# One output projection per scan step instead of two, router logits in two halves, and the layer norm chain moved down, in a fused state-space and expert kernel

## The chip, the core and the metric

The kernel runs on one core of a Trainium2 chip. Its engines run side by side and wait for each other through semaphores: TensorE (PE, with its weight loads as PEld), VectorE (DVE), ScalarE (ACT), GpSimd (POOL) and SyncE (SP), which issues most of the DMAs. The metric is the time of one execution on the device in microseconds.

## What is computed

4096 tokens (32 rows of 128) pass through three parts. The first looks up an embedding by bracket depth. The second is a selective state-space layer, and the third a mixture of 8 experts of which each token takes 2. Cut to what matters here:

```python
h = tok(x, level_emb)                            # [32, 128, 256]
# attention part, on layernorm(h)
xz = x @ w_in.T + b_in;  x_ssm, z = split(xz);  z = silu(z)
h_t = exp(A * dt) * h_{t-1} + dt * B * x_ssm     # scan over time, 16 states per channel
y = (sum(h_t * C) + D * x_ssm) * z
pre = y @ w_out.T + b_out + x                    # "projection"
h = h + layernorm(pre) * gamma + beta            # first norm
# expert part, on layernorm(h)                   # second norm
logits = layernorm(h) @ router_w.T               # 8 experts
eid, gate = top_k(softmax(logits), 2)            # "choose"
pos = running count of tokens per expert         # "place": slot of each token in its expert
out = h + sum of gate * (gelu(x @ w1[eid]) @ w2[eid])
```

## The kernel before, in words

A first stage builds tables (to about 45 us). The scan stage follows, and then the expert stage, a loop over tiles of 256 tokens that starts only when every token of the last chunk has been routed.

**Chunks and steps.** The scan stage takes the tokens in 8 chunks of 512. A chunk has 16 scan steps (`g`), each for 16 channels with their states; every engine's program walks through two half steps (`q`, 0 to 31) per scan step. Each engine executes its instructions in the order written, so that an instruction that waits holds all that stand behind it on its engine. A chunk's later work (projection, norms, routing) is done during the next two chunks: an operation at position 43 of chunk `cp` stands in half step 43 - 32 = 11 of chunk `cp + 2`, between the scans of that chunk.

**One scan step on the engines.** PE expands two tables by matmuls against one-hot marks: the input term ("B", `expand_b`, L1545 and L1546) and the decay and output factors ("A", `expand_ac`, L1506 and L1507). It does B one step ahead and A two steps ahead. ACT exponentiates the A product out of PSUM (L804) and copies the output factor (L815). DVE runs the scan (L1152). POOL multiplies by the output factor (L663 and L687; DVE does three of the 16 at L1158). Every second step PE adds up the states over their channels ("sums", `sum_states`, L1564, with a group opening L1557 and L1558). DVE gates the result with `z` (L1167).

**What shares a buffer.** All A products, the C and Z factors (L1516, L1522) and the transposed rows (T, `turn_x2`, L1592) go through one PSUM bank, each after ACT has copied the one before it (`A_ORDER`). B products, logits (L) and counts (N) take turns in two banks (`B_ORDER`): a product waits until what stood two places before it has been read.

**The chain behind the scan.** For each chunk, in four tiles of 128 tokens: PE projects (`project_out`, L1575 and L1577); DVE takes statistics (L1178; it waits for tiles in pairs, since a PSUM bank holds two), aggregates (L1183, L1185), multiplies by gamma (L1206) and hands the variance (L1189) to ACT for a square root (L843); DVE finishes `h` (L1220), and SP stores it. Second norm: statistics, square root (L846), reciprocal (L1233), shift (L1236, which releases ACT); ACT normalises the rows (L853) and makes their f16 high half (L859), DVE the low half (L1240). PE transposes them (T) and multiplies by the router matrix (`logits`, L1600). DVE chooses the experts in 13 small steps (`choose`, L1261 to L1286), PE counts (L1608, L1609), and DVE places the tokens in 12 small steps (`place`, L1294 to L1326). POOL then sends each token's row to its expert by eight indirect DMAs (L693), one in every second step of chunk `cp + 3`. Expert weights are also split during chunks 1 to 6 (L838 on ACT, L1174 on DVE).

Positions of all this are constants at L378 to L409 (`S_` for DVE, `A_` for ACT, `T_` for PE; `L_STEP`, `N_STEP` and `AFTER_A` count whole steps). The two square roots make ACT change its function table and back (`ACT_TABLE_LOAD`).

Of the kernel before, what the change touches and what calls it, by code (L numbers as in the profile page):

```python
# [20 lines left out]
GROUPS = HID // GCH  # L21
CHUNK = 512
NCHUNK = NTOK // CHUNK
TILES = CHUNK // P
# [3 lines left out]
PG = GROUPS // 2  # L28
# [32 lines left out]
def program(nc, x_tok, level_emb, w_inT, b_in, w_dtT, b_dt, a_log, w_BT, b_B, w_CT, b_C, d_skip,  # L61
# [5 lines left out]
    with ctx:  # L67
# [126 lines left out]
        x2T = [x.rearrange("p (j c t) -> p j c t", j=2, c=2) for x in (spare[:, 1536:2048], spare[:, 2048:2560])]  # L194
# [16 lines left out]
        rw = sb("rw", [P, 2, EXPERTS])  # L211
# [119 lines left out]
        def logit_bank(cp):  # L331
            return item_bank("L", cp, 0)[:, 0:TILES * NE].rearrange("p (j e) -> p j e", e=NE)
# [22 lines left out]
        a_ready, a_copied, ca_ready, ca_copied = sem("a_ready"), sem("a_copied"), sem("ca_ready"), sem("ca_copied")  # L355
        b_ready, scan_done, sum_done, v_done = sem("b_ready"), sem("scan_done"), sem("sum_done"), sem("v_done")
# [18 lines left out]
        STEPS = (NCHUNK + 3) * PG  # L375
        NG = NCHUNK * PG
        T_SUM = 4
        L_STEP, N_STEP = 39, 43  # L378
        AFTER_A = (("C", 0, 0), ("Z", 9, 0), ("Z", 15, 1), ("T", 37, 0), ("T", 38, 1))
        AFTER_B = (("L", L_STEP, 0), ("N", N_STEP, 0))  # L380

        def after_decay(n):
# [12 lines left out]
        a_at = {item: k for k, item in enumerate(A_ORDER)}  # L395
# [6 lines left out]
            c, g = divmod(n, PG)  # L402
            return len(group_list) * c + sum(1 for k in group_list if k < g)

        S_GATE, S_STATS1, S_GAMMA, S_H = (23, 7), (12, 13, 14, 15), 16, 23
        S_STATS2, S_NORM2, S_LOW = 25, 32, 43
        S_CHOOSE, S_PLACE = 2 * (L_STEP - PG) + 3, 2 * (N_STEP - PG) + 3
        A_STD1, A_STD2, A_NORM2, A_HIGH = 20, 31, 37, 40
        T_PROJECT, T_BASE = (9, 10, 11, 12), 20  # L409

        EARLY_CHUNKS = 6
        PER_CHUNK = FIRST_LATE * PIECES // EARLY_CHUNKS
# [520 lines left out]
        def _(dve):  # L933
# [201 lines left out]
            for half in range(2):  # L1135
                turned = "p (r m e) -> p m r e"
                cols = slice(half * P, (half + 1) * P)
                last = v.tensor_scalar(small[:, SCB + half * P:SCB + (half + 1) * P].rearrange("p (m r e) -> p m r e", m=4, r=4),
                                       tmps[3][:, cols].rearrange(turned, m=4, r=4), bc_sum, None, ALU.mult)
# [189 lines left out]
            def routing(cp, q, odd):  # L1329

                i = 2 * (q - S_CHOOSE) + odd
                if 0 <= i < CHOOSE_STEPS:
                    choose(cp, i)
                i = 2 * (q - S_PLACE) + odd
                if 0 <= i < PLACE_STEPS:
                    place(cp, i)

            def body(c, main, prev, prev2):
                for q in range(GROUPS):
                    if main and q % 2 == 0:  # L1340
                        scan(c, q // 2)
                    if prev:
                        routing(c - 1, q, 0)
                    if prev2:
                        routing(c - 2, q + GROUPS, 0)
                    if main:
                        if q % 2 == 1 and q // 2 in VEC_EVEN:
                            mul_even(c, q // 2)
                        if q == S_GATE[0]:
                            gate_z(c, 0)  # L1350
                        if not prev:
                            table_op(q)
                        for k, t in enumerate(early_pieces(c)):
                            if q == piece_slot(k):
                                weight_lo(t)
                    if prev2:
                        end_op(c - 2, q + GROUPS)
                    if prev:
                        if q == S_GATE[1]:
                            gate_z(c - 1, 1)  # L1360
                        end_op(c - 1, q)
                        routing(c - 1, q, 1)
                    if prev2:
                        routing(c - 2, q + GROUPS, 1)


            chunks(body)


# [78 lines left out]
        def _(pe):  # L1448
            mm = nc.tensor.matmul
# [74 lines left out]
            def bank_free(kind, n, k):  # L1524

                at = b_at[kind, n, k]
                if at >= 2:
                    kind, n, k = B_ORDER[at - 2]
                    if kind == "B":
                        pe.wait_ge(scan_done, n + 1)  # L1530
                    elif kind == "L":
                        pe.wait_ge(logit_taken, n + 1)
                    else:
                        pe.wait_ge(cnt_taken, n + 1)
# [57 lines left out]
                        last = nc.tensor.transpose(abank[:, at:at + P], rows4[:, 2 * part_ + j, k * P:(k + 1) * P], ident[:, :])  # L1592
                last.then_inc(a_ready, 1)

            def logits(cp):
                bank_free("L", cp, 0)
                pe.wait_ge(a_copied, a_at["T", cp, 1] + 1)
                for j in range(TILES):
                    for k in range(2):
                        last = mm(logit_bank(cp)[:, j, :], x2T[j // 2][:, j % 2, k, :], rw[:, k, :], start=(k == 0), stop=(k == 1))  # L1600
                last.then_inc(b_ready, 1)

            def count_pairs(cp):

# [6 lines left out]
            def body(c, main, prev, prev2):  # L1611
                if prev and not prev2:
                    pe.wait_ge(ld_g, 48)
                for q in range(GROUPS):
                    g, odd = divmod(q, 2)
                    if prev:
                        for j in range(TILES):
                            if q == T_PROJECT[j]:
                                project_out(c - 1, j)
                        if q == T_BASE:  # L1620
                            row_base_terms(c - 1)
                    if odd:
                        continue
                    n_ = PG * c + g
                    sums = main and g >= T_SUM and g % 2 == 0
                    if n_ == 0:
                        expand_ac(0, 0)
                        expand_c(0)
                        expand_ac(0, 1)
                        expand_b(0, 0)  # L1630
                    if sums and c == 0:
                        sum_states(c, (g - T_SUM) // 2)
                    if n_ + 1 < NG:
                        expand_b(*divmod(n_ + 1, PG))
                    if n_ + 2 < NG:
                        expand_ac(*divmod(n_ + 2, PG))
                    for kind, cp, k in after_decay(n_ + 2):
                        if kind == "C":
                            expand_c(cp)
                        elif kind == "Z":  # L1640
                            expand_z(cp, k)
                        else:
                            turn_x2(cp, k)
                    for kind, cp, k in after_input(n_):
                        if kind == "L":
                            logits(cp)
                        else:
                            count_pairs(cp)
                    if sums and c > 0:
                        sum_states(c, (g - T_SUM) // 2)  # L1650
                    if prev and g < T_SUM and g % 2 == 0:
                        sum_states(c - 1, (g + PG - T_SUM) // 2)
# [101 lines left out]
```

## Time and profile before

| what | value |
|---|---|
| time, median of 3 runs | 937.71 us (934.83, 937.71, 937.81) |
| profiled execution | 936.17 us, its span on the core 934.4 us |
| mean granted TensorE clock | 0.818 of full speed |
| busy: PE, DVE, ACT, POOL | 708.9, 583.8, 469.7, 491.0 us |
| scan stage, start of the first to end of the last scan | 45.5 to 503.1 us |
| expert stage, first product to end | 560.6 to 934.4 us |
| chunks 0 to 6, from a chunk's first scan to the next chunk's | 80.85, 43.50, 57.04, 56.53, 55.95, 56.66, 56.18 us |

Times in the views are in microseconds from the start of the span. A row of the timeline tells what an engine did, for how long, and, in brackets, how long the engine stood idle before it and what ended the wait. Chunk 5, from 339.34 to 396.00 us, serves as the example of a chunk in the steady part.

### The profile page before, as it was taken

The numbers are of one execution on the slowest core, as the hardware profiler recorded it, in microseconds if no ns is written. First come the engines' busy times: TensorE is split into PE (matmuls) and PEld (weight loads), VectorE is DVE, ScalarE is ACT, GpSimd is POOL, SyncE is SP. The second block draws the span as 40 slices with busy tenths as digits, with TensorE's granted clock in tenths as the row PEclk, the third lists the DMA queues.
The fourth block names the chain that finished last, engine by engine and source line by source line (L and its number), as shares of the span: only waits on it lengthen the run. The fifth ranks groups of instructions, "written<-read, shape, count | busy, mean of one in ns | idle before, by whom it ended". The sixth has DMA issues, their size and how long they took to land.

```text
span 934.4 us, 17792 instructions
## 1 busy us (share of the span) xinstructions
PE 708.9 (76%) x5348; PEld 457.7 (49%) x5349; DVE 583.8 (62%) x1124; ACT 469.7 (50%) x789; POOL 491.0 (53%) x426
## 2 busy tenths in 40 slices
PE   2244668777858779586786408999999999999993
PEld 1111123232413324132232306888888888888882
DVE  6897879688697976879777542555543333333330
ACT  3233346655455564454643206777765555555550
POOL 3376678755878776787777440223332222233222
PEclk8555578785877867787697657999999999999997
DMA  6999401001111110111001112555553233223311
GB/s 216 302 294 296 114 14 55 24 1 46 46 63 41 38 61 29 63 47 41 17 17 51 55 58 75 137 137 139 150 108 52 48 51 54 46 46 51 51 23 22
DMA packets 63985, 74.30 MB, mean 80 GB/s; under 512 B 5896, under 2 KB 57647, under 8 KB 63665
## 3 DMA queue, kind: packets, MB, share of 16 engines
q1 hardware_dynamic: 51632, 57.90, 21.3%
q0 software_dynamic: 12288, 15.58, 9.7%
q8 instruction: 36, 0.59, 0.3%
q14 instruction: 29, 0.23, 0.1%
HBM read 31.44 MB, written 43.52 MB: 80 GB/s over the span
## 4 chain that ended last, share of the span: by engine, by line
PE 59%; DVE 18%; issue 9%; ACT 8%; DMA 2%; POOL 2%; SPq 0%; POOLq 0%; ACTq 0%; DVEq 0%
PE bank L1687 6%; PE ybank L1564 6%; PE bank L1689 6%; PE bank L1688 6%; DVE weights L1152 5%; PE pre L1575 4%; PE pre L1703 4%; PE pre L1702 4%; PE pre L1704 4%; PE bank L1506 2%; PE ybank L1702 2%; PE ybank L1704 2%; PE ybank L1703 2%; ACT arena L804 2%; PE misc L1671 1%
## 5 line engine op out<-in xcount | busy, mean ns | idle before, releaser
L726 POOL DMA_INDIRECT out<-arena x64 | 103.1, 1611 | 267.8 <-DVE arena L1423 238.5
L687 POOL TENSOR_TENSOR weights<-weights,arena 128x512 f32<-128x512 f32 x128 | 175.5, 1372 | 48.8 <-DVE weights L1158 33.3
L1404 DVE SCALAR_TENSOR_TENSOR arena<-arena 128x512 f16<-128x512 f32 x128 | 88.5, 692 | 98.0 <-ACT arena L912 97.7
L1687 PE MATMUL bank<-arena,weights 128*128 128x256 f16 x512 | 141.1, 276 | 3.4 <-ACT arena L902 3.4
L1688 PE MATMUL bank<-arena,weights 128*128 128x256 f16 x512 | 140.7, 275 | 0.0
L1689 PE MATMUL bank<-arena,weights 128*128 128x256 f16 x512 | 140.2, 274 | 0.0
L908 ACT ACTIVATE arena<-bank 128x512 f32<-128x512 f32 x128 | 76.5, 598 | 122.9 <-PE bank L1689 118.5
L1152 DVE TENSOR_TENSOR_SCAN weights<-arena,bank 128x512 f32<-128x512 f32 x58 | 70.3, 1213 | 67.9 <-issue 39.3
L804 ACT ACTIVATE arena<-bank 128x504 f32<-128x504 f32 x100 | 59.0, 590 | 105.5 <-PE bank L1506 102.6
L1564 PE MATMUL ybank<-weights,sel 128*32 128x512 f32 x512 | 98.5, 856 | 4.0 <-POOL weights L687 4.0
L1506 PE MATMUL bank<-arena 64*128 64x256 f16 x256 | 60.6, 326 | 50.2 <-ACT arena L804 15.6
L663 POOL TENSOR_TENSOR weights<-weights,arena 128x504 f32<-128x504 f32 x55 | 69.1, 1256 | 48.8 <-DVE weights L1152 47.0
L1703 PE MATMUL pre<-weights,arena 128*128 x336 | 91.6, 273 | 0.0
L1704 PE MATMUL pre<-weights,arena 128*128 x336 | 91.6, 273 | 0.0
L1702 PE MATMUL pre<-weights,arena 128*128 x336 | 91.6, 273 | 0.0
L912 ACT ACTIVATE arena<-arena 128x512 f16<-128x512 f32 x128 | 80.7, 630 | 5.0
L1545 PE MATMUL misc<-arena 96*128 96x256 f16 x128 | 40.0, 329 | 34.8 <-DVE weights L1152 34.8
L663 POOL TENSOR_TENSOR weights<-weights 128x504 f32<-128x504 f32 x49 | 55.7, 1137 | 16.8 <-DVE weights L1152 16.5
L1507 PE MATMUL bank<-arena 64*128 64x256 f16 x256 | 61.4, 327 | 0.0
L1506 PEld LDWEIGHTS bank<-arena 64*128 64x128 f16 x256 | 15.0, 99 | 89.7 <-issue 29.9
L1687 PEld LDWEIGHTS bank<-arena,weights 128*128 x512 | 49.8, 97 | 11.0 <-issue 3.8
L1688 PEld LDWEIGHTS bank<-arena,weights 128*128 x512 | 50.5, 99 | 6.8
(265 smaller groups left out, 1615.4 us busy)
## 6 DMA issues: line engine op xcount, KB each, us to landing
dispatch_rows<-weights SPq DMA_DIRECT2D x18, 1192.5 KB, 16.1
arena<-in_w SPq DMA_DIRECT2D x64, 256.0 KB, 3.9
arena<-dispatch_rows SPq DMA_DIRECT2D x33, 265.0 KB, 2.9
out<-rows SPq DMA_DIRECT2D x8, 512.0 KB, 3.4
weights<-in_a_log SPq DMA_DIRECT2D x1, 2048.0 KB, 10.7
weights<-level_scratch SPq DMA_DIRECT2D x1, 1024.0 KB, 5.7
out<-arena POOLq DMA_INDIRECT x64, 3.8
weights<-in_w_inT SPq DMA_DIRECT2D x2, 256.0 KB, 2.9
```

What stands on the lines that cost most here:

```text
L663: g.tensor_tensor(segs(even_part(n_))[:, :, 1:], segs(odd_part(n_))[:, :, 0:SEQ // 2 - 1], segs(caslot(n_))[:, :, 1:], ALU.mult).then_inc( ...
L687: g.tensor_tensor(pair, pair, c_sb[c % 2].unsqueeze(1).to_broadcast([P, 2, PAIRS]), ALU.mult).then_inc(odd_p, 1)
L726: g.indirect_dma_start(out=out, out_offset=bass.IndirectOffsetOnAxis(tok_i[s][:, k:k + 1], 0), in_=y_sb[s][:, k, :], in_offset=None, compu ...
L1152: v.tensor_tensor_scan(odd_part(n_), aslot(n_), item_bank("B", n_, 0)[:, :], 0.0, ALU.mult, ALU.add).then_inc(scan_done, 1)
L1506: a_last = mm(abank[:, half], ac_table[UP, cols], two_marks[:, pairs_of(c)], start=True, stop=True)
L1564: last = mm(ybank[32 * m:32 * m + 32, :], sel[:, blk, :], both_parts(g0 + m // 2, m % 2), start=False, stop=(blk == 3))
L1687: mm(o, wh, x_T[s][:, 0, c, :], start=(c == 0), stop=False)
L1688: mm(o, wh, x_T[s][:, 1, c, :], start=False, stop=False)
L1689: last = mm(o, wl, x_T[s][:, 0, c, :], start=False, stop=(c == 1))
L1702: mm(o, hh, wh, start=(j == 0), stop=False)
L1703: mm(o, hh, wl, start=False, stop=False)
L1704: last = mm(o, hl, wh, start=False, stop=(j == 7))
```

## The change

The four projections of a chunk move from half steps 9, 10, 11 and 12 to 9, 11, 13 and 15, so that one stands in each scan step where two stood before. The first norm's statistics follow (12 to 15 become 12, 14, 16, 18), and everything behind them moves down by three half steps (gamma, square roots, `h`, second statistics, low half). The normalising on ACT and its high half move by two half steps, the transposes by two whole steps, logits by one step, counts by two, choose and place by two and four half steps. Place now ends in the first three half steps of chunk `cp + 3`, so DVE's program gets a third call of `routing`. The logits are issued in two halves, each after the copy of its own two tiles, the second one step later.

```diff
-        L_STEP, N_STEP = 39, 43
-        AFTER_A = (("C", 0, 0), ("Z", 9, 0), ("Z", 15, 1), ("T", 37, 0), ("T", 38, 1))
+        L_STEP, N_STEP = 40, 45
+        AFTER_A = (("C", 0, 0), ("Z", 9, 0), ("Z", 15, 1), ("T", 39, 0), ("T", 40, 1))
...
-        S_GATE, S_STATS1, S_GAMMA, S_H = (23, 7), (12, 13, 14, 15), 16, 23
-        S_STATS2, S_NORM2, S_LOW = 25, 32, 43
+        S_GATE, S_STATS1, S_GAMMA, S_H = (23, 7), (12, 14, 16, 18), 19, 26
+        S_STATS2, S_NORM2, S_LOW = 28, 35, 46
         S_CHOOSE, S_PLACE = 2 * (L_STEP - PG) + 3, 2 * (N_STEP - PG) + 3
-        A_STD1, A_STD2, A_NORM2, A_HIGH = 20, 31, 37, 40
-        T_PROJECT, T_BASE = (9, 10, 11, 12), 20
+        A_STD1, A_STD2, A_NORM2, A_HIGH = 23, 34, 39, 42
+        T_PROJECT, T_BASE = (9, 11, 13, 15), 23
...
                     if prev2:
                         routing(c - 2, q + GROUPS, 0)
+                    if c >= 3:
+                        routing(c - 3, q + 2 * GROUPS, 0)
...
                     if prev2:
                         routing(c - 2, q + GROUPS, 1)
+                    if c >= 3:
+                        routing(c - 3, q + 2 * GROUPS, 1)
...
-            def logits(cp):
-                bank_free("L", cp, 0)
-                pe.wait_ge(a_copied, a_at["T", cp, 1] + 1)
-                for j in range(TILES):
+            def logits(cp, part_):
+                if part_ == 0:
+                    bank_free("L", cp, 0)
+                pe.wait_ge(a_copied, a_at["T", cp, part_] + 1)
+                for j in (2 * part_, 2 * part_ + 1):
                     for k in range(2):
-                        last = mm(logit_bank(cp)[:, j, :], x2T[j // 2][:, j % 2, k, :], rw[:, k, :], start=(k == 0), stop=(k == 1))
-                last.then_inc(b_ready, 1)
+                        last = mm(logit_bank(cp)[:, j, :], x2T[part_][:, j % 2, k, :], rw[:, k, :], start=(k == 0), stop=(k == 1))
+                if part_ == 1:
+                    last.then_inc(b_ready, 1)
...
+                    if n_ % PG == (L_STEP + 1) % PG and 0 <= (n_ - L_STEP) // PG < NCHUNK:
+                        logits((n_ - L_STEP) // PG, 1)
                     if n_ + 1 < NG:
                         expand_b(*divmod(n_ + 1, PG))
...
-                            logits(cp)
+                            logits(cp, 0)
```

## Rows read from the trace of the kernel before

**Rows 1.** Busy time by stretch: length, engines with instruction counts, clock, DMA share, GB/s.

```profile
339.34:373.40 34.06, 30.52 (x178) 13.24 (x175) 24.96 (x39) 19.08 (x34) 25.06 (x21) 0.77 0.11 36
373.40:396.00 22.60, 12.33 (x78) 3.74 (x75) 20.12 (x51) 11.11 (x19) 17.98 (x16) 0.77 0.21 66
560.60:934.40 373.80, 354.92 (x3336) 315.65 (x3336) 147.67 (x298) 215.84 (x362) 103.13 (x64) 0.97 0.37 74
```

**Rows 2.** Timeline of DVE in chunk 5: start, duration, engine, line.

```profile
339.34 1.22 DVE L1152 TENSOR_TENSOR_SCAN weights<-arena,bank 128x512 f32<-128x512 f32 x1 [3.00 <-PE bank L1546]
...
340.67 1.09 DVE L1236 SCALAR_TENSOR_TENSOR nrm<-mv,nrm 128x4 f32<-128x4 f32 x1
...
345.25 0.93 DVE L1174 SCALAR_TENSOR_TENSOR weights<-arena,weights 128x512 f16<-128x512 f32 x1
...
360.12 1.22 DVE L1152 TENSOR_TENSOR_SCAN weights<-arena,bank 128x512 f32<-128x512 f32 x1 [5.95 <-issue]
...
367.08 0.88 DVE L1206 SCALAR_TENSOR_TENSOR rows<-pre,mv,gamma_b 128x256 f32<-128x256 f32 x2
...
370.54 1.20 DVE L1152 TENSOR_TENSOR_SCAN weights<-arena,bank 128x512 f32<-128x512 f32 x1
...
373.40 1.21 DVE L1152 TENSOR_TENSOR_SCAN weights<-arena,misc 128x512 f32<-128x512 f32 x1
```

**Rows 3.** Timeline of PE in the same chunk, steps 3 to 8.

```profile
349.09 0.66 PE L1592 MATMUL bank<-ident,rows 128*128 128x128 f32 x4 [1.51 <-ACT arena L804]
...
351.92 1.12 PE L1592 MATMUL bank<-ident,rows 128*128 128x128 f32 x4 [1.08 <-ACT arena L804]
...
353.72 1.93 PE L1564 MATMUL ybank<-weights,sel 128*32 128x512 f32 x8
...
355.58 2.08 PE L1575 MATMUL pre<-wo,arena 128*128 128x256 f32 x4
...
359.42 0.28 PE L1545 MATMUL bank<-arena 96*128 96x256 f16 x1
...
360.29 1.13 PE L1575 MATMUL pre<-wo,arena 128*128 128x256 f32 x4
...
361.56 1.13 PE L1575 MATMUL pre<-wo,arena 128*128 128x256 f32 x4
...
363.71 1.06 PE L1564 MATMUL ybank<-weights,sel 128*32 128x512 f32 x8
...
366.32 0.40 PE L1522 MATMUL bank<-arena 64*128 64x512 f16 x1 [0.67 <-ACT arena L804]
366.65 1.95 PE L1600 MATMUL misc<-rw,weights 128*128 128x8 f32 x16
```

**Rows 4.** Timeline of ACT, early and late in chunk 5.

```profile
345.08 1.08 ACT L853 ACTIVATE rows<-rows,nrm 128x256 f32<-128x256 f32 x2
...
346.54 0.58 ACT L804 ACTIVATE arena<-bank 128x504 f32<-128x504 f32 x1
...
389.12 1.28 ACT L846 ACT_TABLE_LOAD   x1
...
391.93 0.59 ACT L804 ACTIVATE arena<-bank 128x504 f32<-128x504 f32 x1
```

**Rows 5.** Timeline of DVE at the end of chunk 5.

```profile
389.89 0.14 DVE L1307 COPY seen<-seen 128x16 f32<-128x16 f32 x1
...
392.99 1.04 DVE L1326 TENSOR_TENSOR slot_i<-red,drop 128x8 int32<-128x8 f32 x1
396.00 1.22 DVE L1152 TENSOR_TENSOR_SCAN weights<-arena,bank 128x512 f32<-128x512 f32 x1 [1.97 <-PE bank L1546]
```

**Rows 6.** The same operations of place for the last chunk, after the scan stage.

```profile
542.82 0.17 DVE L1307 COPY seen<-seen 128x16 f32<-128x16 f32 x1
...
544.50 0.17 DVE L1326 TENSOR_TENSOR slot_i<-red,drop 128x8 int32<-128x8 f32 x1
```

**Rows 7.** Timeline of DVE, the first scan of chunk 2.

```profile
169.82 1.22 DVE L1152 TENSOR_TENSOR_SCAN weights<-arena,bank 128x512 f32<-128x512 f32 x1 [4.65 <-issue]
```

## The prediction

> **What bounds the kernel now.** I read the busy time by stretch first. The expert stage, 373.8 us with PE busy for 354.9 of them [rows 1], contains nothing that the change touches, so what can change lies in the scan stage. There I took one steady chunk, the sixth, from its first scan at 339.34 to the next chunk's at 396.00, which is 56.66 us. The reader is to see that it falls into two parts. In the first, up to scan 10 (34.06 us), PE is busy for 30.52 us and DVE for only 24.96; in the second (22.60 us), DVE is busy for 20.12 and PE for 12.33 [rows 1]. So PE bounds the first part and DVE the second. POOL, with 25.06 and 17.98 us, has 13.6 us to spare in a chunk.
>
> The timeline of DVE shows where the first part loses time: scan 6 starts at 360.12 after 5.95 us of idleness [rows 2]. The timeline of PE shows why. The first group of transposes waits 1.51 us and the second 1.08 for ACT's copies; behind them stand a sum (1.93 us) and two projections (2.08 us for four passes of the first); and only then, at 359.42, comes the input product that scan 6 needs [rows 3]. The same sum takes 1.06 us and the same passes 1.13 a few microseconds later: this run of work started at half the clock, after PE's waits, and the mean granted clock is 0.77 in both parts [rows 1, 3].
>
> **What the change does to the first part.** It takes one projection and both transpose groups out of the way of scan 6, but nothing off PE. Everything taken out is executed before scan 10 all the same, so it is the way to scan 10 that counts. I follow it from the chunk's first scan.
>
> *DVE, to the shift that releases ACT.* Before, the shift (L1236) stands in the second half step and starts 1.33 us after the scan [rows 2]. Now it stands behind two more scans, the last six parts of place, a weight split and the reciprocal. Three scans are 3.6 us, the split 0.93, the shift itself 1.09 [rows 2], the reciprocal about 0.2 (an estimate from the small operations of [rows 6]). The six parts of place take 1.85 us where nothing runs beside them, from 542.82 to 544.67 [rows 6]; in a chunk the last of them alone takes 1.04 us in place of 0.17 [rows 5, 6], so up to 2.7. Sum 7.7 to 8.5; I take 8.2.
>
> *ACT.* It runs about a step ahead of DVE and used to find the shift long done. The slack is now three half steps in place of four, and it will wait. Queued behind that wait are the copies of two A products, and PE needs them. A pair of normalisations and a copy take 1.46 us (345.08 to 346.54), the other pair 1.08, two copies 2 x 0.58 [rows 4]: 3.7 us. The high half moves behind the second of these copies, so it no longer counts here.
>
> *PE, to the start of scan 6's input product.* An A product (about 0.35 us), the sums' opening (0.7 from the end of the transposes at 353.04 to 353.72), one sum and one projection: at half clock 0.35 + 0.7 + 1.93 + 2.3 = 5.3, at full clock 0.35 + 0.4 + 1.06 + 1.27 = 3.1 [rows 3]. I take 4.3, since PE has little to do before it. By this, scan 6 comes about 17 us after the chunk's first scan, where it now comes after 20.8 [rows 2].
>
> *PE, from there to the end of the second half of the logits.* Before, 359.42 to 368.60 is 9.2 us. Into this stretch move one projection (1.27, from 360.29 to 361.56), two groups of transposes, one more sum (1.06), and one more step of input products (0.87, from 359.42 to 360.29) [rows 3]. Each transpose group follows an A product and has to wait until that is copied, as the Z product does for 0.67 us; with about 0.5 for itself (0.66 as shown, overlapping what follows) it costs 1.2. Together 14.9 us at full clock. If two sums and two projections run at half clock, 2 x 0.87 + 2 x 0.95 = 3.6 are added. I take 15.5, between 14.9 and 18.5, nearer the low end because a dense run was at full speed before.
>
> *DVE, from the logits to scan 10.* Two gamma pairs, the variance and the first choose steps took 3.5 us before (367.08 to 370.54) [rows 2]. Now one pair (0.88) is left behind scan 10, and a multiplication (0.7) comes in: 2.6 to 4.2, I take 3.3. They used to run beside the logits, and now follow them.
>
> The first part: 8.2 + 3.7 + 4.3 + 15.5 + 3.3 = 35.0 us, against 34.06. The gain at scan 6 is given back by scan 10. The statistics' new waits (tile pairs, each for a projection one half step ahead in place of two) cost nothing more: the next input product stands behind the same projection.
>
> **What it does to the second part.** DVE loses the six parts of place, 2.7 us, and gains a gamma pair (0.88) and four choose steps (about 0.8, at 0.2 each as in [rows 6]). The idle 1.97 us before the next chunk's first scan [rows 5] came while ACT changed its function table and back, 389.12 to 391.93 [rows 4]; the second square root now stands in the next chunk's second step, beside place. 22.60 - 2.7 + 1.7 - 1.97 = 19.6 us. Against it: the counts move to step 13, so the input product of step 15 shares a bank with that of scan 14 and waits for that scan. From there PE has two input steps, the C factor and a sum until the next chunk can start, about 4 us at full and 6 at half clock, where DVE has 5.5 of work. I take 20.2, between 19.6 and 22.6 (nothing gained).
>
> **Queues.** SP's store of `h` passes no weight load, since the last of a chunk stands at half step 18; twelve half steps remain until ACT asks whether it has landed. POOL's first send of a chunk follows place by one half step; the multiplications of step 1, which it has to do first, cover this. With that cover gone, POOL would wait for DVE's place, and eight sends and all later multiplications with it.
>
> **Sum.** 35.0 + 20.2 = 55.2 against 56.66, 1.5 less in each of chunks 2 to 7: 9 us. Chunk 1 has no chain of an earlier chunk, but the table change that lies in the 4.65 us of idleness before chunk 2 [rows 7] goes away: I count 2 of its 2.8. The last chunk's chain after the scans keeps its order; halved logits can bring half of their 1.95 us [rows 3], 1. Together 12 us from the profiled execution's 936.2: 924, and since the median of the runs is 1.5 above that execution, 926.
>
> **The rivals.**
>
> *The full gain* (chance 0.12). PE stays at full clock and place meets no POOL operation: 7.7 + 3.7 + 3.1 + 14.9 + 2.6 = 32.0 and 19.6, so 51.6, 5 less per chunk: about 905. For it: POOL often stands idle while a chunk starts. Against it: PE waits on ACT just before its dense run, as now.
>
> *It moves the waits and no more* (0.13). PE's 30.5 us of the first part are all still there, and scan 10 is what it works towards. If the first part takes 36.5, the chunks keep their 56.7, and the time stays near 935 (937.7 less the 3 us of chunk 1 and the last chain), within 0.3%, which is about what a measurement of this kernel can tell from no change.
>
> *The chunk's start gets too heavy* (0.15), slower. Place, split and shift now stand between scans 0 and 3, and ACT, then PE, wait for the shift. DVE's operations that take 1.04 in a chunk and 0.17 alone [rows 5, 6] stretch while POOL works. If four of the six parts stretch by 0.87 in place of one, the shift comes 2.6 us later, and with the second part at 21.2 a chunk takes 58.8, 2.1 more: 937.7 + 13 - 3 = 948. It decides once the shift ends more than some 10 us after the chunk's first scan. The Trainium skill ("GPSIMD Engine Reference", Specifications) says that GpSimd shares its SBUF interfaces with VectorE and that they contend when a DVE instruction has two SBUF inputs; the trace agrees with 1.04 against 0.17, and by this rule the stretch would hold for most of place's parts.
>
> *The clock* (0.10), slower. The dense run from 351.9 on ends its slow spell only at 358.4; broken up by three waits of about 0.7 us, it could stay at half clock: 3.6 us more in the first part, a chunk of 58.8, and 937.7 + 13 - 3 = 948. The rows show both levels, 1.06 and 1.93 for a sum, after waits of 1.1 to 1.5 us [rows 3]. The Trainium skill ("TensorE: Matmul & The Clock Gate", HAM oscillation) teaches that bursts with idle gaps between them are throttled again and again; the rule speaks against cutting up a dense run, and by it this rival's time would be the likely one.
>
> **How the numbers follow.** The forecast (rebalanced, 926) has 0.50. Faster by over 0.3%: 0.50 + 0.12 = 0.62; same 0.13; slower 0.15 + 0.10 = 0.25. The range, 908 to 943, reaches most of the way to the full gain and to the two slower cases; 1 in 10 is left out on either side. The forecast's own range, from its terms, is 915 to 935.
>
> **What would show it.** Right: DVE's idleness before scan 6 falls below 3 us, and new idleness of 1 to 2 us stands before scans 7, 8 and 9, ended by PE; in the first steps ACT waits for L1236; the first part takes 34 to 36 us, the second about 20. Wrong: the first part below 32 or above 38, the second no shorter than 22, a granted clock far from 0.77, or POOL waiting for place.

## The result and the profile after

The change makes the kernel slightly slower: 940.23 us (median of 18 runs, 937.54 to 947.27) against 937.51 us (18 runs), a ratio of 1.0048 with a 95% interval of 1.0025 to 1.007. The profiled execution took 938.59 us with a span of 936.8, 2.4 us more than the one before. The forecast was 926 us: the time lies inside the stated range of 908 to 943, but it moved the other way.

The 2.4 us are a sum of gains and losses, read as distances between first scans of chunks in the two traces. Chunk 1 takes 40.71 us in place of 43.50 and chunk 2 53.92 in place of 57.04, so 5.9 us are gained. Chunks 3 to 6 take 57.33, 57.67, 57.79 and 56.38, together 3.9 us more than before. Chunk 7, to its last scan, takes 2.7 us more, the stretch from there to the first product with an expert's weights (562.85 before) 1.6 more (62.55 against 60.99), what follows 0.6 more, and the scans start 0.4 earlier.

Chunk 5 after the change runs from 335.54 to 393.33, with scan 10 at 370.89. These are its two parts in the view of busy time by stretch (length; PE, PEld, DVE, ACT, POOL with instruction counts; clock; DMA share; GB/s):

```profile
335.54:370.89 35.35, 29.10 (x181) 12.38 (x179) 25.06 (x45) 20.40 (x37) 28.29 (x23) 0.83 0.11 35
370.89:393.33 22.44, 14.13 (x77) 4.32 (x70) 21.99 (x46) 9.69 (x17) 16.08 (x14) 0.67 0.21 66
```

The first part is what was forecast, 35.35 us where 35.0 stood. The second is 22.44 us in place of 20.2, practically what it was [rows 1], and DVE is busy for all but 0.45 us of it. The work was taken out of DVE's second part, the idleness went too, and still the part is no shorter.

The timeline of DVE in the first part shows the way to scan 10 as it was worked out (start, duration, engine, line, operands; in brackets the idle time before and what ended it):

```profile
335.54 1.21 DVE L1152 TENSOR_TENSOR_SCAN weights<-arena,bank 128x512 f32<-128x512 f32 x1
...
337.08 0.96 DVE L1313 TENSOR_TENSOR slot<-kept 128x32 f32<-128x32 f32 x1
...
338.21 1.27 DVE L1316 TENSOR_TENSOR slot<-slot,row_base 128x32 f32<-128x32 f32 x1
...
341.16 1.05 DVE L1326 TENSOR_TENSOR slot_i<-red,drop 128x8 int32<-128x8 f32 x1
...
344.07 0.15 DVE L1236 SCALAR_TENSOR_TENSOR nrm<-mv,nrm 128x4 f32<-128x4 f32 x1
...
354.32 1.22 DVE L1152 TENSOR_TENSOR_SCAN weights<-arena,bank 128x512 f32<-128x512 f32 x1 [3.32 <-PE bank L1550]
357.12 0.43 DVE L1178 BATCH_NORM_STATS2 bn<-pre 128x6 f32<-128x256 f32 x1 [1.57 <-PE pre L1581]
...
362.19 1.22 DVE L1152 TENSOR_TENSOR_SCAN weights<-arena,bank 128x512 f32<-128x512 f32 x1 [1.45 <-issue]
```

The shift ends 8.7 us after the first scan (forecast 8.2). On the way to it three of place's six last parts are long, where the forecast had one. Scan 6, the 354.32 row, waits 3.32 us instead of 5.95 [rows 2], a little more than the 3 that the prediction named, and comes 18.8 us after the first scan instead of 20.8. New idleness of 1.1 to 1.6 us stands before later scans, statistics and the logits' copy, so the gain at scan 6 is given back, as forecast.

The second part is where the forecast failed. First five small DVE operations of the kernel before (chunk 5), then the same five after the change, and then POOL after the change in the same stretch:

```profile
373.30 0.18 DVE L1271 SCALAR_TENSOR_TENSOR lg<-hot,lg 128x32 f32<-128x32 bf16 x1
...
374.73 0.19 DVE L1250 TENSOR_TENSOR eq<-lg,top 128x32 f32<-128x32 f32 x1
...
377.33 1.20 DVE L1282 TENSOR_TENSOR weights<-dif,top 128x32 f32<-128x32 f32 x1
...
378.64 0.94 DVE L1286 CAST weights<-tok_f 128x4 int32<-128x4 f32 x1
...
388.62 0.21 DVE L1304 TENSOR_TENSOR pos<-counts,seen 128x64 f32<-128x64 f32 x1
```

```profile
373.61 1.15 DVE L1271 SCALAR_TENSOR_TENSOR lg<-hot,lg 128x32 f32<-128x32 bf16 x1
...
376.00 1.10 DVE L1250 TENSOR_TENSOR eq<-lg,top 128x32 f32<-128x32 f32 x1
...
379.84 1.03 DVE L1282 TENSOR_TENSOR weights<-dif,top 128x32 f32<-128x32 f32 x1
...
380.99 1.27 DVE L1286 CAST weights<-tok_f 128x4 int32<-128x4 f32 x1
...
392.23 1.18 DVE L1304 TENSOR_TENSOR pos<-counts,seen 128x64 f32<-128x64 f32 x1
393.33 1.21 DVE L1152 TENSOR_TENSOR_SCAN weights<-arena,bank 128x512 f32<-128x512 f32 x1
```

```profile
373.41 1.30 POOL L687 TENSOR_TENSOR weights<-weights,arena 128x512 f32<-128x512 f32 x1
375.97 1.09 POOL L663 TENSOR_TENSOR weights<-weights 128x504 f32<-128x504 f32 x1 [1.25 <-DVE weights L1152]
...
379.74 1.08 POOL L663 TENSOR_TENSOR weights<-weights,arena 128x504 f32<-128x504 f32 x1
380.97 1.27 POOL L687 TENSOR_TENSOR weights<-weights,arena 128x512 f32<-128x512 f32 x1
...
392.03 1.30 POOL L687 TENSOR_TENSOR weights<-weights,arena 128x512 f32<-128x512 f32 x1
```

After the change each of the five starts when a POOL multiplication has just begun and ends within 0.1 us of that multiplication's end: L1250 at 377.10 beside 377.06, L1304 at 393.41 beside 393.33. In the same kernel, behind the scan stage where POOL multiplies nothing, the five take 0.17 to 0.23 us. Before, L1282 and L1286 were long already; L1271, L1250 and L1304 were not.

DVE and POOL also follow each other in a fixed order: POOL's 375.97 multiplication was released by a DVE scan (1.25 us idle before it), DVE's next small operation ends only with that multiplication, and DVE's next scan stands behind it. The Trainium skill ("SBUF — State Buffer", Who interferes with whom) calls the ports that DVE shares with GpSimd an exclusive lock, held for the whole instruction by whoever starts first; it names DVE instructions with two SBUF inputs, and casts and tensor-scalar operations in certain modes. The rows agree, down to the CAST at 380.99.

The account of chunk 5's second part, each term summed from the rows of DVE's timeline in both kernels:

| term of the second part | forecast, us | measured, us |
|---|---|---|
| idle time | -1.97 | 2.48 to 0.45: -2.0 |
| last six parts of place leave | -2.7 | -2.8 |
| a gamma pair comes in | +0.88 | +0.86 |
| `choose`: nine operations before, thirteen after | +0.8 | 3.89 to 6.85: +3.0 |
| first six parts of place, which stay | 0 | 1.68 to 2.64: +1.0 |

The last two rows hold 3.2 us that the forecast did not have. The four steps that come into `choose` take 1.96 us instead of 0.8, the nine that were there 4.89 instead of 3.89. The removed parts were priced rightly; what came in and what stayed was stretched.

### The profile page after: what moved, and what is told of

It reads as the page before. It is cut to its first block, busy times and chain, and to the rows that moved or that the text cites. A ratio compares the mean times of both kernels' runs of the same rounds, so it can differ in the third digit from the quotient of the medians.

```text
span 936.8 us, 17792 instructions
## 1 busy us (share of the span) xinstructions
PE 714.2 (76%) x5348; PEld 457.6 (49%) x5349; DVE 591.3 (63%) x1124; ACT 469.9 (50%) x789; POOL 493.4 (53%) x426
## 4 chain that ended last, share of the span: by engine, by line
PE 51%; DVE 18%; issue 8%; ACT 4%; POOL 1%; DMA 1%; ACTq 0%; DVEq 0%; POOLq 0%; SPq 0%
PE bank L1695 6%; PE bank L1697 6%; PE bank L1696 6%; DVE weights L1152 4%; PE pre L1711 4%; PE pre L1710 4%; PE pre L1712 4%; PE pre L1579 4%; PE ybank L1568 3%; PE ybank L1712 2%; PE ybank L1711 2%; PE ybank L1710 2%; PE bank L1605 2%; ACT arena L804 2%; PE misc L1679 1%
## 5 line engine op out<-in xcount | busy, mean ns | idle before, releaser
L687 POOL TENSOR_TENSOR weights<-weights,arena 128x512 f32<-128x512 f32 x128 | 174.1, 1361 | 41.8 <-DVE weights L1158 26.2
L1510 PE MATMUL bank<-arena 64*128 64x256 f16 x256 | 62.4, 334 | 63.3 <-ACT arena L804 37.3
L663 POOL TENSOR_TENSOR weights<-weights,arena 128x504 f32<-128x504 f32 x55 | 68.5, 1245 | 51.4 <-DVE weights L1152 48.6
L1152 DVE TENSOR_TENSOR_SCAN weights<-arena,bank 128x512 f32<-128x512 f32 x52 | 63.1, 1213 | 45.4 <-PE bank L1550 19.6
L663 POOL TENSOR_TENSOR weights<-weights 128x504 f32<-128x504 f32 x49 | 61.3, 1251 | 19.4 <-DVE weights L1152 19.1
L1549 PE MATMUL misc<-arena 96*128 96x256 f16 x140 | 45.2, 337 | 27.5 <-DVE weights L1152 27.5
L1511 PE MATMUL bank<-arena 64*128 64x256 f16 x256 | 63.1, 335 | 0.0
L1152 DVE TENSOR_TENSOR_SCAN weights<-arena,misc 128x512 f32<-128x512 f32 x48 | 58.0, 1208 | 1.5 <-PE misc L1550 1.5
L1695 PEld LDWEIGHTS bank<-arena,weights 128*128 x512 | 49.9, 97 | 11.1 <-issue 3.8
```

The source lines that it names most:

```text
L663: g.tensor_tensor(segs(even_part(n_))[:, :, 1:], segs(odd_part(n_))[:, :, 0:SEQ // 2 - 1], segs(caslot(n_))[:, :, 1:], ALU.mult).then_inc( ...
L687: g.tensor_tensor(pair, pair, c_sb[c % 2].unsqueeze(1).to_broadcast([P, 2, PAIRS]), ALU.mult).then_inc(odd_p, 1)
L1152: v.tensor_tensor_scan(odd_part(n_), aslot(n_), item_bank("B", n_, 0)[:, :], 0.0, ALU.mult, ALU.add).then_inc(scan_done, 1)
L1695: mm(o, wh, x_T[s][:, 0, c, :], start=(c == 0), stop=False)
```

## The experiments

Chunk figures below are means over chunks 3 to 6, first part and second part. Before: 33.2 + 23.15 = 56.3 us. After: 34.85 + 22.45 = 57.3 us. The theory at this point was that DVE's second part is set by small operations that wait for POOL. The rivals were that the cut-up PE work, the halved logits or place's new position is the cost by itself. Ratios are to the kernel before, run on the same chip.

**The spread undone.** All the chain stays in its late position, and two projections stand in a step as before.

```diff
-        T_PROJECT, T_BASE = (9, 11, 13, 15), 23
+        T_PROJECT, T_BASE = (9, 10, 11, 12), 23
```

> The changed kernel with the four projections back at half steps 9 to 12, all else as changed. If the spread itself is what brings scan 6 forward, a chunk gets 1 to 1.5 us longer than in the changed kernel (57.5) and the time rises to about 948. If the spread is neutral, because scan 10 waits for the same work either way, the time stays within 3 us of the changed kernel's 940 and the first part of a chunk near 35 us.

945.58 us, ratio 1.009 (1.0055 to 1.0124). Chunks take 35.6 + 22.45 = 58.1 us: the first part grows by 0.75, less than the 1 to 1.5 expected, and the second is unchanged to a hundredth. The spread itself is a gain, and the second part doesn't depend on it.

**The logits in one piece.**

```diff
                     if n_ % PG == (L_STEP + 1) % PG and 0 <= (n_ - L_STEP) // PG < NCHUNK:
+                        logits((n_ - L_STEP) // PG, 0)
                         logits((n_ - L_STEP) // PG, 1)
```

The first half's own call is taken out.

> The changed kernel with both halves of the logits issued together, where the second half stands. If halving is worth anything, a chunk gets up to 1 us longer (946). If not, the time stays at 940 and the sum of step 8 comes about 1 us earlier.

941.79 us, ratio 1.0062 (1.0029 to 1.0095), which overlaps the changed kernel's interval; the second part is 22.43. The halving is not the cause.

**Place one step earlier** (`N_STEP` 44 in place of 45).

> The changed kernel with counts one step and place two half steps earlier, so that four of place's parts instead of six stand behind the next chunk's first scan. By the theory that place before the last chunk's gate costs the tail its 2 us, the time after the last scan falls by 1 us; the period stays within 0.5 us of 57.5, since the same operations stand in steps that VectorE bounds either way. If what counts is how little stands at the chunk's start, a chunk gets 1 us shorter: 934.

943.17 us, ratio 1.0068 (1.0018 to 1.0118). Its ten runs spread from 936 to 958 us, and the profiled execution took 950.29, so its chunk times are not set beside the others. The stretch behind the last scan takes 61.0 us against 62.55, 1.5 shorter where 1 was expected; the tail is taken up again below.

**POOL's work cut, in both kernels.** POOL multiplies 64 of the 512 columns at L687; the other columns' products are left out, and the routing differs with them. The multiplications at L663 stay whole.

```diff
-                g.tensor_tensor(pair, pair, c_sb[c % 2].unsqueeze(1).to_broadcast([P, 2, PAIRS]), ALU.mult).then_inc(odd_p, 1)
+                g.tensor_tensor(pair[:, :, 0:32], pair[:, :, 0:32], c_sb[c % 2][:, 0:32].unsqueeze(1).to_broadcast([P, 2, 32]), ALU.mult).then_inc(odd_p, 1)
```

> The kernel before, with GpSimd's second multiplication (by the C factor) done for 64 of 512 columns only; the output is not the reference's, and what counts is the period of a chunk. GpSimd then works some 16 us less per chunk. If VectorE's small operations are long because GpSimd works beside them, they shrink from 15.0 us a chunk towards 10, and the second part from 22.6 to 20. If feeding sets the period, it stays at 56.

> The changed kernel with the same cut. By the theory of contention, the small operations shrink from 17.4 us a chunk to about the same 10 as in the kernel before with the cut, and the changed kernel's chunk, now 1 us longer, becomes 1 to 3 us shorter than that one's. By the theory that the new waits between the projections cost the time, it stays 1 us longer.

One run each: 895.84 us for the kernel before, 889.35 us for the changed one. Both include an expert stage some 20 us shorter (352 us against 372), which I put down to the routing, so the chunks are what counts: 31.8 + 22.9 = 54.7 us against 34.8 + 19.0 = 53.8. The sign of the change turns, and by the second part alone; the first stays longer, by 2.9 us. The busy time of chunk 5's second part in the changed kernel with this cut, and the five small DVE operations:

```profile
356.04:375.19 19.15, 12.91 (x72) 3.77 (x66) 18.37 (x47) 9.22 (x16) 9.87 (x15) 0.65 0.24 77
```

```profile
358.77 0.20 DVE L1271 SCALAR_TENSOR_TENSOR lg<-hot,lg 128x32 f32<-128x32 bf16 x1
...
360.21 1.10 DVE L1250 TENSOR_TENSOR eq<-lg,top 128x32 f32<-128x32 f32 x1
...
363.63 1.03 DVE L1282 TENSOR_TENSOR weights<-dif,top 128x32 f32<-128x32 f32 x1
...
364.78 0.32 DVE L1286 CAST weights<-tok_f 128x4 int32<-128x4 f32 x1
...
374.63 0.23 DVE L1304 TENSOR_TENSOR pos<-counts,seen 128x64 f32<-128x64 f32 x1
```

The program of DVE is the same as in the rows after the change. The three operations that stood beside L687 fall from 1.15, 1.27 and 1.18 us to 0.20, 0.32 and 0.23; the two that stand beside L663, which was left whole, still take 1.10 and 1.03. An operation shortens only where its multiplication was shortened. The 22 small operations of the second part (up to 128 elements per partition, statistics not counted; means of chunks 3 to 6) take 6.67 us in place of 10.41, and the part is 19.0 us in place of 22.45. So about 3.4 us of the changed kernel's second part goes with the work that was cut from POOL.

In the kernel before, the second part was expected to fall to 20 with the cut and did not: 22.9 us against 23.15. Its 29 small operations take 8.85 us in place of 9.49. L1286 falls from 0.94 to 0.32 there, but L1250 now meets an uncut multiplication and takes 1.66 in place of 0.19, and DVE stands idle for 3.3 us of the part. So the cut shows what bounds the second part of the changed kernel, not of the kernel before.

**Place and sends later.** Place moves to steps 5 to 8 of chunk `cp + 3`, where DVE waits for PE; POOL's sends have to follow it, one in each of steps 8 to 15. Then the same in the kernel before (with the third call of `routing`).

```diff
-        L_STEP, N_STEP = 40, 45
+        L_STEP, N_STEP = 40, 52
...
-                    if c >= 3 and g_ % 2 == 1:
+                    if c >= 3 and g_ >= PG // 2:
```

> The changed kernel with counts and place moved to steps 4 to 8 of the third chunk on, where VectorE is idle, and the sends to steps 8 to 15, one in each. If VectorE's work bounds the second part and place is what fills it and the chunk's start, steps 14 to 1 lose about 3 us of small operations: 54.5 us a chunk, and 2 to 3 us less after the last scan: 922. If PE's and ScalarE's feeding sets these steps, the chunk keeps 57 us, and only the 2 to 3 us at the end go: 937.

> The kernel before with the same late place and sends. By the theory that VectorE bounds the second part, place leaves it and falls into the 5.95 us of idleness before scan 6: 3 us less per chunk in chunks 3 to 7 and 2.5 less after the last scan: about 920. By the theory of feeding, the next chunk's first scan waits for ScalarE's table change and PE as before: a chunk of 56 us, 934 in all.

On the changed kernel: **915.63 us, ratio 0.9776 (0.9751 to 0.9801)**, faster than both kernels and than the 922 expected. Chunks take 33.0 + 20.7 = 53.7 us, where 54.5 were expected. Chunk 5 by stretch:

```profile
325.04:358.07 33.03, 27.08 (x177) 11.95 (x169) 28.81 (x51) 19.46 (x36) 26.98 (x22) 0.84 0.08 25
358.07:378.80 20.73, 15.85 (x84) 4.63 (x80) 20.49 (x40) 10.63 (x18) 18.05 (x16) 0.58 0.28 91
```

DVE is busy for 28.81 us in the first part in place of 25.06, and the part is still 2.3 us shorter: place's work, stretched or not, lies where DVE used to stand idle, and the shift ends 6.7 us after the first scan in place of 8.7.

On the kernel before: 936.01 us, ratio 0.9991 (0.9968 to 1.0014), where 920 was expected. Chunks take 35.9 + 19.5 = 55.4 us: the second part falls by 3.65, but the first, which takes place in, grows by 2.7. The 1.0 us per chunk that is left is lost in the tail, which grows from 61.0 to 68.9. The last scan starts at 494.82 there, and the gate behind it waits 7.94 us; the sum that it needs waits for POOL:

```profile
504.23 0.69 DVE L1167 TENSOR_TENSOR arena<-ybank,arena 128x512 f32<-128x512 f32 x1 [7.94 <-PE ybank L1568]
```

```profile
502.23 1.93 PE L1568 MATMUL ybank<-weights,sel 128*32 128x512 f32 x8 [4.23 <-POOL weights L687]
```

POOL's last multiplication ends at 502.17, 7.4 us after the last scan's start. With eight sends in the last eight steps POOL is behind when the scans end; the sends alone do not explain it, for in the 915.63 us kernel, with the same sends, the last multiplication ends after 4.5 us and the tail is 61.7. The gate comes 3.6 us later than in the kernel before; the other 4.3 us of the tail are not accounted for.

**Sends alone, and late place with paired projections.** The first keeps place at 45 and moves only the sends; the second is the 915.63 us kernel with projections at (9, 10, 11, 12).

> The changed kernel with POOL's eight sends of a chunk in steps 8 to 15 in place of every second step; place stays where the change put it. It separates the two edits of the run with late place and late sends (915.6 us). Theory that place's position between the chunk's end and the shift is what costs: chunks stay at 57 to 58 us, the shift still starts 8 to 8.5 us after the first scan, time 936 to 943. Rival, that the sends early in the chunk delay POOL, and so the even parts and sums: chunks fall by 2 us or more, time below 928.

> Late place and late sends as in the 915.6 us run, but the four projections back in half steps 9, 10, 11, 12. If spreading the projections is worth what it was worth with place in its early position (0.75 us per chunk, 5 us in all), the time is 919 to 923. If the late place alone brings the gain and the spread nothing, 914 to 917. If the spread is worth more once DVE no longer sets the second part, above 924.

Sends alone: 946.13 us, ratio 1.0098 (1.0068 to 1.0127), above both ranges named, chunks 35.7 + 22.45 = 58.1. So the sends' new place costs 0.8 us per chunk, and against this kernel place's move from 45 to 52 alone brings 4.4 us per chunk. Late place with pairs: 933.96 us, ratio 0.9957 (0.9933 to 0.9981), chunks 36.5 + 20.7 = 57.3. The spread is then worth 3.5 us per chunk, against 0.75 with place at 45. That is the case named as above 924. DVE stands idle for 6.6 to 6.8 us in the first part of chunks 4 to 6 there, against 3.9 to 4.6 in the 915.63 us kernel, with the same operations to do. That PE's way to scan 10 sets this part once DVE is unloaded would fit, but was not tried by itself.

**Place alone, in the kernel before.** The counts at step 45 with the third call of `routing`; projections, norms and logits as before.

```diff
-        L_STEP, N_STEP = 39, 43
+        L_STEP, N_STEP = 39, 45
...
+                    if c >= 3:
+                        routing(c - 3, q + 2 * GROUPS, 0)
...
+                    if c >= 3:
+                        routing(c - 3, q + 2 * GROUPS, 1)
```

> The kernel before with one part of the change alone: counts at step 45 in place of 43, so that place runs over the end of the chunk, with the third call of routing; projections, norms and logits stay. Theory that the extra work comes from place crossing the chunk's end, whose small DVE operations there run beside POOL: the small operations rise from 15 to 16 us or more per chunk, chunks become about 57 us, time 939 to 946. Rival, that the later gammas and choose steps of the changed kernel, pushed into the second part by the spread, are what costs: chunks stay at 56.3 or fall by 0.5, time 930 to 938.

923.76 us, ratio 0.9839 (0.9791 to 0.9888): a gain of 1.6%, where the theory that place's crossing of the chunk's end costs asked for 939 to 946. **That theory falls.** The rival named 930 to 938, which is too high as well: chunks fall by 1.8 us, to 34.06 + 20.45 = 54.5. Chunk 5 by stretch:

```profile
331.58:365.71 34.13, 30.48 (x178) 13.16 (x175) 27.96 (x52) 19.16 (x34) 27.05 (x22) 0.77 0.11 36
365.71:386.21 20.50, 12.42 (x76) 3.67 (x75) 19.83 (x40) 11.13 (x19) 17.96 (x16) 0.72 0.23 72
```

The second part is 20.5 us, near the forecast's 20.2, with place out and nothing new in. It goes back to 22.45 when the chain behind the scan moves down with it: the run with the spread undone differs from this one in that and in the halved logits, and stands 3.5 us per chunk higher, 1.5 in the first part and 2.0 in the second. The small operations of the second part take 8.2 us here and 10.4 there.

**Place at 48**, between 45 and 52, with the late sends.

> The changed kernel with place at step 48, between the changed kernel's 45 (940 us) and the late run's 52 (915.6 us), and POOL's sends in steps 8 to 15 as in the late run. Place then starts behind the first scans of chunk cp + 3 and stands around the shift (L1236) that ACT waits for. If all the gain comes from clearing the chunk's end, the time is within 3 us of the late run, 914 to 919, and the second part 20.7. If what stands ahead of the shift is what costs, the second part is 20.7 but the first grows by 1 to 2.5 us over the late run's 33, time 922 to 935.

937.86 us, ratio 1.002 (0.9988 to 1.0052), a little above both ranges named. The second part is 20.7, as with 52, but the first is 35.7 on the mean and 36.65 in chunk 5; chunk 7 takes 57.0 us to its last scan, against 46.8 with place at 52. The timeline of PE in chunk 5:

```profile
344.71 0.61 PE L1561 MATMUL ybank<-arena 64*128 64x512 f16 x1 [1.68 <-DVE arena L1167]
```

The expectation named the shift. What PE is seen waiting for is the gate (L1167), which now stands behind thirteen operations of place and starts 13.2 us after the first scan (7.8 with place at 52); PE's sums need the bank that it empties. The shift, ending 8.0 us after the first scan in place of 6.7, is late as well, and the two were not told apart.

**The tail.** In chunk 8's place, where no scans run, the last six parts of place go behind the last gate.

```diff
-                    if c >= 3:
+                    if c == NCHUNK and q >= 8:
+                        routing(c - 3, q + 2 * GROUPS - 8, 0)
+                    elif c >= 3 and c != NCHUNK:
                         routing(c - 3, q + 2 * GROUPS, 0)
```

The call for the odd parts, further down, is changed in the same way.

> Only in the stretch after the last scan of chunk 7, the last six parts of place of chunk 5 stand four steps later on DVE, behind the reciprocal, the shift (L1236) and the second gate (L1167). Theory that the tail is longer because these parts stand before the last gate: the gate comes about 0.8 us earlier, PE's first projection follows sooner and at full clock, and the stretch from the last scan to the first expert product falls from 62.5 to 60.5-61.2 us; time 1 to 2 us below the changed kernel's, about 938-939. Rival, that the tail is longer through the later positions of the projections and norms themselves: stretch stays 62-63 us and time 940.

936.47 us, ratio 1.0008 (0.9989 to 1.0028); the stretch behind the last scan takes 61.56 us, a little above the range named and 1.0 us less than in the changed kernel. DVE's last part of place and gate, first in the changed kernel, then with the edit:

```profile
507.75 0.17 DVE L1326 TENSOR_TENSOR slot_i<-red,drop 128x8 int32<-128x8 f32 x1
507.95 0.18 DVE L1233 RECIPROCAL nrm<-nrm 128x4 f32<-128x4 f32 x1
508.17 0.23 DVE L1236 SCALAR_TENSOR_TENSOR nrm<-mv,nrm 128x4 f32<-128x4 f32 x1
508.31 0.68 DVE L1167 TENSOR_TENSOR arena<-ybank,arena 128x512 f32<-128x512 f32 x1
```

```profile
511.96 0.16 DVE L1236 SCALAR_TENSOR_TENSOR nrm<-mv,nrm 128x4 f32<-128x4 f32 x1
512.94 0.69 DVE L1167 TENSOR_TENSOR arena<-ybank,arena 128x512 f32<-128x512 f32 x1 [0.82 <-PE ybank L1572]
```

In the changed kernel the gate follows DVE's own queue without a gap, 6.24 us after the last scan (508.31 - 502.07). With the edit it waits for PE, 4.99 us after (512.94 - 507.95). The ratio lies 0.4% below the changed kernel's 1.0048, with intervals that touch; the 1.0 us of this stretch is about a quarter of that, and the rest has no cause shown.

## Why the prediction was wrong, point by point

*The first part* came as forecast, 35.35 us in chunk 5 (34.85 on the mean) for 35.0, in part by luck. Measured in chunk 5 as the prediction cut it, the terms are 8.7 + 3.6 + 5.4 + 15.4 + 2.3 for 8.2 + 3.7 + 4.3 + 15.5 + 3.3. Two misses of about 1 us cancel: PE ran at half clock up to scan 6's product (granted clock 0.50 from 347.82 to 353.20), and the way from the logits to scan 10 was shorter, where the variance (L1189) took 0.19 us for 1.78 before. (The prediction's 14.9 us at full clock add up to 14.8 from its own figures, which changes nothing.)

Inside the first term two more cancel: the six parts of place took 4.7 us for at most 2.7, and the shift and the split 0.15 and 0.67 for 1.09 and 0.93. Scan 6 came after 18.8 us for about 17. The given-back gain, new idleness behind scan 6, and ACT's wait for the shift (2.76 us before L853 at 344.26) are there. The 34.06 us that the forecast started from were above the mean of chunks 3 to 6, which is 33.2: against it the first part grew by 1.65 us, not by 0.9.

*The second part* is the step that failed: "DVE loses the six parts of place, 2.7 us, and gains a gamma pair (0.88) and four choose steps (about 0.8, at 0.2 each as in [rows 6])", to 20.2 us. The sign that the prediction named for being wrong, "the second no shorter than 22", is there: 22.44. The first two terms and the idle time came as forecast. The four choose steps were mis-sized, 1.96 us for 0.8, and the assumption that what stays keeps its durations was put at nothing without a reason: the other choose steps took 1.0 us more and the first half of place 1.0 more. The operations that became long meet POOL's multiplications and end with them. With POOL's work cut the part is 19.0 us, so the overshoot goes with that work. This does not test the sum term by term, because the cut also shortens an operation that was long in the kernel before (L1286, 0.94). The price of an operation was taken from rows of a stretch where POOL multiplied nothing, although [rows 5] showed 1.04 us for one of them; the prediction let the stretch grow only among the place parts at the chunk's start.

*The sum* needed 1.5 us less in each of chunks 2 to 7. Chunk 2 gained 3.1; chunks 3 to 7 lost 0.2 to 2.7 each, so that the six together took 3.4 us more where 9 less were forecast. *Chunk 1* was forecast 2 us shorter and is 2.8 shorter: right. *The last chain* was forecast 1 us shorter and is 1.6 longer: place's last six parts, moved past the chunk's end, stand in front of the last gate, which the forecast did not look at. One microsecond of it is shown by the tail's experiment.

*The rivals.* "The chunk's start gets too heavy" has the mechanism that came true, small DVE operations stretched by POOL. At the chunk's start it came as well, with three long parts of place where this rival named four. But the shift ended after 8.7 us, under its limit of 10, and the first part stayed in the forecast; it is the second part, at 22.45, that went past the 21.2 it named. "The clock" did not come: behind PE's three waits of 0.67 to 0.68 us, which end at 355.35, 358.63 and 363.10, four passes of a projection take 1.03 to 1.13 us, as at full clock, and from scan 6 to scan 10 the granted clock is 1.00, where it was 0.87 before. The rule that the prediction drew from the Trainium skill ("TensorE: Matmul & The Clock Gate", HAM oscillation) is told there of a kernel that waits for a DMA after each burst of products. The waits here did not bring it about. "It moves the waits and no more" describes the time best, but not the reason: PE's part moved as forecast, and the loss is DVE's.

What the change consists of can now be priced, per chunk: place moved alone -1.8 us, the chain moved down behind it +3.5 (with the halved logits, of which no cost is seen), the spread -0.75. The chain's later position was needed for the spread, and at place's position it cost more than the spread brings. With place in steps 5 to 8 the balance turns.

What stays open: the chain's +3.5 us is not divided among gamma, norms and `choose`; no cause is shown for the 2.7 us that chunk 7 lost; and in two of these profiles (logits in one piece, and the tail) a single chunk took about 61.5 us where its neighbours took 57 to 58, in its first part, without a cause that I could show.

## What to carry to other kernels

Where two engines block each other, price a small operation by where it will stand, not by its row in a quiet stretch: the CAST of 0.17 us took 1.27. Moving work out of the stretch that DVE bounds pays only if nothing goes back into it, so run each piece of such an edit by itself; here one piece alone gave 1.6%. Fill the waits of the idle engine instead (915.63 us), and measure it: in the kernel before, the same move gained nothing (936.01). Look at what is queued behind the moved work, above all gates that another engine needs, and at the end of the pipeline where the cover is gone.

## What was not expected of the hardware

A DVE operation of 4 elements per partition (CAST, L1286) took 0.17 us where POOL multiplied nothing, 0.32 us beside POOL's multiplication of 64 columns (0.32 us) and 1.27 us beside the full one (1.27 us), the whole duration of that multiplication. And the two engines stayed in that order from chunk to chunk: the second part took 22.42 to 22.45 us in chunks 2 to 6 alike, where the kernel before varied between 22.55 and 25.04.
